# Second edge pass of a two-layer GNN: the steps of edges and node chunks as a list of places, with a second node chunk as a place of its own

## The chip, the cores and the metric

The kernel runs on one core of one Trainium2 chip. The metric is the device time of one execution in microseconds. Five engines run side by side, each through its own instructions in order, and wait for one another by semaphores: TensorE (PE, with its weight loads as PEld), VectorE (DVE), ScalarE (ACT), GpSimd (POOL) and SyncE (SP, which here only issues DMAs).

## What is computed

Two graph layers on 30,000 nodes with 128 features and 30,000 edges, sorted by their target `dst`. The first layer is a softmax-weighted sum over the edges, a batch norm and an ELU, with a residual and a layer norm; it gives `x1`. The second layer, in which the change lies, is:

```
edge_feat = concatenate([x[src], x[tgt]], axis=1)
h = relu(edge_feat @ W1 + b1)
w = sigmoid(h @ W2 + b2)[:, 0]
agg = segment_sum(w[:, None] * x[src], tgt, num_segments=30000)
attended = x + agg
out = (attended - mean) * rsqrt(var + eps) * gamma + beta      # over the features
return layernorm(x + out)
```

## The kernel before

The second layer runs as one pass over 60 edge steps and 60 node chunks. Edge step k takes 500 edges (four tiles of 125), node chunk c takes 500 nodes (four tiles of 125 rows). The sums `agg` are kept transposed in one SBUF table, `node_table`. Since the edges are sorted by target and lie thickest at small targets, `released(c, chunks)` gives, ahead of the run, the number of edge steps that must be in the table before chunk c is complete: 9 for chunk 0, 40 for chunk 24, 53 for chunk 44, 60 for chunks 56 to 59.

An edge step is spread over the engines with lags, in numbers of steps:

- SP, `map_load` (lag 0): the load of the step's relative targets to all partitions (`rel_scratch`, L449), then four loads of windows of `x1` (L458).
- POOL, `gather1` (lag 0): four indirect gathers of source rows (L576).
- DVE, `make_onehot` (lag 0, L1128), which needs `rel_scratch`.
- PE, `turn_rows` (L691) and `expand` (lag 1, L667), `hidden_rows` (L781, L782) and `logit_rows` (lag 2, L788), `sum_rows` (lag 3, L799); ACT copies and applies relu and exp between them (L850, L853, L981, L986).
- DVE, `add_one`, `invert`, `pick_rows` (lag 2, L1292, L1295, L1303), and `add_sums` (lag 4, L1316), which adds into `node_table`. `sum_rows(k)` waits until the sums of step k-1 are added, so that PE cannot run further ahead of DVE.

A node chunk, with lags of its own:

- SP, `x1_load` three places ahead (L516). It waits for `attend` of the chunk three before, that is, for the chunk of the place at which it is issued. `out_store` (L519) comes three places behind.
- POOL, `add_beta` (lag 0, L621).
- PE, `attend` (lag 0, L807 and L809), into one of two PSUM banks during the edge pass and into any of the eight behind it.
- ACT, `square_rows` (L998) and `inverse_a` (L1005, L1007) at lag 0; `inverse_b` (L1012, L1014) and `norm_out` (L1020) at lag 2.
- DVE, `scale_rows` (L1325), `add_xb` (L1331), `stats_b` (L1335), `moments_b` (L1340) at lag 1 and `shift_b` (L1344) at lag 2.

The number of 128-wide blocks that a step's windows span, `blocks(k)`, is 1 up to step 21, 2 from 22 and 3 from 47. The order in which an engine takes the parts of edges and of chunks at one step is that of its list of stages. `node_steps` gives each chunk its step, and at most one chunk to a step:

```python
at = max(at + 1, released(c, chunks) + DRAIN - 1)
steps[at] = c
```

So chunk 0 stands at step 13 and chunk 22 at step 43; from there on the chunks are complete earlier than their turn comes, each step has one chunk, the last edge work is at step 63 with chunk 42, and chunks 43 to 59 follow alone, at steps 64 to 80. A second form of the pass, for edges that don't suit the windows, is in the program too and isn't taken on this input.

Of the kernel before, what the change touches and what calls it, by code (L numbers as in the profile page):

```python
# [43 lines left out]
TPC = 4  # L44
# [75 lines left out]
def node_steps(chunks):  # L120

    at, steps = -1, {}
    for c in range(chunks):
        at = max(at + 1, released(c, chunks) + DRAIN - 1)
        steps[at] = c
    return steps


def att_places(chunks, nodes):


    place, before = {}, {}
    last = {}
    for s in sorted(nodes):
        c = nodes[s]
        place[c] = ATT_BANK + c % 2 if s < chunks + DRAIN else c % 8
        before[c] = last.get(place[c], -1)
        last[place[c]] = c
    return place, before


def interleaved(chunks, nodes, *stages):
# [26 lines left out]
def gnn_two_layers(nc, x, src, dst, snorm, w_fc, gamma0, beta0, w1, b1, w2, b2, gamma1, beta1, out):  # L169
# [11 lines left out]
    NODES_NARROW, NODES_WIDE = node_steps(EC), {EC + DRAIN + c: c for c in range(EC)}  # L181
# [13 lines left out]
    with ExitStack() as ctx:  # L195
# [209 lines left out]
        def _(sp):  # L405
# [114 lines left out]
            def l1_loads(narrow):  # L520
                if narrow:
                    interleaved(EC, NODES_NARROW, ("edge", 0, map_load(L1)), ("node", -LOAD_AHEAD, x1_load), ("node", STORE_LAG, out_store))
                else:
                    pipeline(sp, EC, ESLOTS, (0, gate_load(L1, keep_dram, L1["y_ready"])))
                    wide_sums(L1, agg_dram, 1)
                    interleaved(EC, NODES_WIDE, ("node", -LOAD_AHEAD, x1_load), ("node", STORE_LAG, out_store))
# [6 lines left out]
        def _(pool):  # L533
# [93 lines left out]
            def l1_pool(narrow):  # L627
                if narrow:
                    interleaved(EC, NODES_NARROW, ("edge", 0, gather1), ("node", 0, add_beta))
                else:  # L630
                    staged_pass(L1, x1_dram, agg_dram, 2 * 16 * EC)
                    pool.wait_ge(wide_kept, 2 * NCH)
                    interleaved(EC, NODES_WIDE, ("node", 0, add_beta))
# [4 lines left out]
        def _(pe):  # L638
# [173 lines left out]
            def attend_narrow(c, u, i):  # L812
                pe.wait_ge(added, TPC * released(c, EC))
                attend(*att_places(EC, NODES_NARROW), c, u, i)
            def attend_wide(c, u, i):
                attend(*att_places(EC, NODES_WIDE), c, u, i)
            def l1_pe(narrow):
                if narrow:
                    interleaved(EC, NODES_NARROW, ("edge", 2, hidden_rows), ("edge", 1, turn_rows(L1, rows1)),
                                ("edge", 1, expand(L1)), ("node", 0, attend_narrow), ("edge", 2, logit_rows), ("edge", 3, sum_rows))  # L820
                else:
                    pipeline(pe, EC, ESLOTS, (2, hidden1), (3, turn_back(L1, lambda u: aggT[u])), (1, turn(L1)), (2, logit1))
                    wide_turn(L1, 1)
                    interleaved(EC, NODES_WIDE, ("node", 0, attend_wide))
# [7 lines left out]
        def _(act):  # L832
# [154 lines left out]
            def squares(nodes):  # L987
                place, _ = att_places(EC, nodes)
# [33 lines left out]
            def l1_act(narrow):  # L1022
                if narrow:
                    interleaved(EC, NODES_NARROW, ("edge", 2, relu_rows), ("node", 2, inverse_b), ("edge", 1, copy_in(L1, xsT1, xdT1, L1["product"], True)),
                                ("edge", 2, sigmoid_rows), ("node", 2, norm_out), ("node", 0, squares(NODES_NARROW)), ("node", 0, inverse_a))
                else:
# [5 lines left out]
                    interleaved(EC, NODES_WIDE, ("node", 2, inverse_b), ("node", 2, norm_out), ("node", 0, squares(NODES_WIDE)), ("node", 0, inverse_a))  # L1032
# [8 lines left out]
        def _(dve):  # L1041
# [275 lines left out]
            def scale_gamma(nodes):  # L1317
                place, _ = att_places(EC, nodes)
# [27 lines left out]
            def l1_dve(narrow):  # L1346
                if narrow:
                    dve.wait_ge(cols_zeroed, NCH)
                    interleaved(EC, NODES_NARROW, ("edge", 4, add_sums), ("edge", 0, make_onehot(L1)), ("node", 1, scale_gamma(NODES_NARROW)), ("node", 2, shift_b),
                                ("node", 1, add_xb), ("edge", 2, add_one), ("node", 1, stats_b), ("edge", 2, invert), ("node", 1, moments_b),  # L1350
                                ("edge", 2, pick_rows))
                else:
                    pipeline(dve, EC, ESLOTS, (2, step1))
                    dve.wait_ge(wide_kept, 2 * NCH)
                    interleaved(EC, NODES_WIDE, ("node", 1, scale_gamma(NODES_WIDE)), ("node", 2, shift_b), ("node", 1, add_xb), ("node", 1, stats_b), ("node", 1, moments_b))
# [25 lines left out]
```

## Time and profile before

| | |
|---|---|
| median of three runs | 1450.78 us (1449.79 to 1453.87) |
| profiled execution | 1452.0 us, of which 1450.1 us from its first to its last instruction |
| mean granted TensorE clock | 0.835 of full speed |
| busy: PE, DVE, ACT, POOL | 69%, 83%, 65%, 58% of the span |
| second edge pass | one-hot of step 0 at 856 us, of step 59 at 1321 us |
| node chunks alone | the last 17 chunks, scaled by DVE from 1363 to 1440 us |

A busy share is an average over stages with different limits. For this change only the stretch from edge step 44, at about 1180 us, to the end counts, and there the engines are read place by place. Times in the rows are counted from the first instruction.

### The profile page before, as it was taken

The page shows a single profiled execution, that of the slowest core. Times are in us where ns is not written, and L with a number is a line of the kernel's source. Part 1 is how long each engine was busy: PE and PEld are TensorE (multiplying, and loading weights), DVE is VectorE, ACT ScalarE, POOL GpSimd, SP SyncE. Part 2 cuts the span into 40 slices and gives each one's busy share as a digit, 9 for nine tenths or more (in the row PEclk, how much of TensorE's full clock was granted, in tenths as well). Part 3 has the DMA queues.
Part 4 walks back from the last instruction along what each step waited for, and adds up shares of the span by engine and source line. Part 5 has one row for each costly group of instructions (what it writes and reads, how often), then busy time and mean ns, then how long its engine had stood idle before and what let it go on. Part 6 is the DMA issues. An engine that isn't in the chain of part 4 may idle for free.

```text
span 1450.1 us, 23233 instructions
## 1 busy us (share of the span) xinstructions
PE 1001.2 (69%) x5382; PEld 756.2 (52%) x5382; DVE 1206.5 (83%) x3332; ACT 945.0 (65%) x2445; POOL 834.2 (58%) x653
## 2 busy tenths in 40 slices
PE   3667678878888872013333328889999999999652
PEld 2445456666666752002222216667777787787431
DVE  3899999999999994989999944467998888888765
ACT  9777777787777771028888833345556666555676
POOL 5877777777767600015544447888888777661221
PEclk9898999998899996555555559999999999999875
DMA  4433344444454403755565654446655666663332
GB/s 99 109 100 94 95 117 124 125 122 129 122 150 145 145 27 119 212 138 127 150 152 151 151 128 110 121 120 162 160 161 161 167 176 176 181 176 107 96 108 84
DMA packets 265481, 191.92 MB, mean 132 GB/s; under 512 B 43744, under 2 KB 251739, under 8 KB 265339
## 3 DMA queue, kind: packets, MB, share of 16 engines
q1 hardware_dynamic: 226939, 159.08, 40.4%
q0 software_dynamic: 38400, 31.28, 9.0%
q8 instruction: 48, 0.79, 0.2%
q14 instruction: 94, 0.77, 0.2%
HBM read 158.85 MB, written 30.90 MB: 131 GB/s over the span
## 4 chain that ended last, share of the span: by engine, by line
DVE 21%; PE 16%; POOL 8%; issue 7%; ACT 6%; DMA 5%; SPq 1%; DVEq 1%; ACTq 0%; POOLq 0%
POOL arena L576 7%; PE psum L799 4%; PE psum L667 4%; DMA arena<-rel_scratch 3%; DVE arena L1235 3%; DVE arena L1269 3%; DVE arena L1263 3%; ACT arena L1020 2%; DVE node_table L1211 2%; DVE arena L1325 2%; ACT arena L998 1%; PE psum L809 1%; DVE arena L1244 1%; PE psum L807 1%; PE psum L781 1%
## 5 line engine op out<-in xcount | busy, mean ns | idle before, releaser
L576 POOL DMA_INDIRECT arena<-in_x,idx_all x240 | 358.9, 1496 | 143.9 <-issue 75.5
L576 POOL DMA_INDIRECT arena<-x_scratch,idx_all x240 | 297.1, 1238 | 89.8 <-issue 79.1
L667 PE MATMUL psum<-arena 128*128 128x125 f32 x1776 | 221.4, 278 | 0.4 <-DMA arena<-x_scratch 0.4
L759 PE MATMUL psum<-ident,arena 128*120 128x128 f32 x250 | 66.1, 430 | 215.0 <-POOL arena L612 215.0
L667 PEld LDWEIGHTS psum<-arena 128*128 128x128 f32 x1776 | 211.1, 194 | 0.9 <-issue 0.8
L725 PE MATMUL psum<-arena 125*128 125x128 f32 (+2 forms) x532 | 134.6, 407 | 107.6 <-ACT arena L860 107.6
L612 POOL TENSOR_TENSOR arena<-arena 128x600 f32<-128x600 f32 x50 | 72.5, 1450 | 234.6 <-ACT arena L949 234.6
L759 PEld LDWEIGHTS psum<-ident,arena 128*120 128x120 f32 x250 | 45.8, 213 | 236.0 <-POOL arena L612 214.1
L725 PEld LDWEIGHTS psum<-arena 125*128 125x128 f32 x532 | 94.5, 218 | 130.9 <-ACT arena L860 118.7
L621 POOL TENSOR_TENSOR arena<-arena,be_row 125x512 f32<-125x512 f32 x60 | 76.3, 1272 | 124.9 <-DVE arena L1331 124.5
L1128 DVE TENSOR_SCALAR arena<-arena,win_f 128x500 f32<-128x500 f16 x222 | 105.8, 515 | 46.4 <-DMA arena<-rel_scratch 41.4
L1020 ACT ACTIVATE arena<-arena 125x128 f32<-125x128 f32 x240 | 98.7, 482 | 67.2 <-DVE arena L1344 67.2
L799 PE MATMUL psum<-arena 125*128 125x128 f32 (+2 forms) x532 | 115.6, 363 | 4.2 <-DVE node_table L1316 4.1
L1316 DVE TENSOR_TENSOR node_table<-psum,node_table 128x256 f32 (+2 forms) x240 | 96.5, 402 | 25.8 <-DVE node_table L1316 1.5
L691 PE MATMUL psum<-ident,arena 125*128 125x125 f32 x480 | 74.1, 277 | 51.2 <-DMA arena<-x_scratch,idx_all 39.8
L874 ACT COPY node_table<-psum 128x256 f32 (+2 forms) x240 | 84.7, 353 | 31.7 <-PE psum L725 11.9
L691 PEld LDWEIGHTS psum<-ident,arena 125*128 125x128 f32 x480 | 58.1, 144 | 89.1 <-DMA arena<-x_scratch,idx_all 54.4
L1303 DVE TENSOR_SCALAR arena<-iota_f,rel_col,gate 125x256 f32<-125x256 f32 (+2 forms) x240 | 92.8, 467 | 0.8
L799 PEld LDWEIGHTS psum<-arena 125*128 125x128 f32 x532 | 84.4, 196 | 14.4 <-DVE node_table L1316 4.6
L909 ACT ACTIVATE arena<-arena 128x500 f32<-128x500 f32 x60 | 37.3, 622 | 81.3 <-DVE arena L1157 81.3
L853 ACT COPY arena<-psum 128x500 f32<-128x500 f32 x120 | 70.1, 584 | 29.9 <-PE psum L667 29.9
L1325 DVE SCALAR_TENSOR_TENSOR arena<-psum,arena,g_row 125x128 f32<-125x128 f32 x240 | 67.1, 340 | 26.9 <-ACT arena L1007 26.9
(129 smaller groups left out, 2535.2 us busy)
## 6 DMA issues: line engine op xcount, KB each, us to landing
arena<-rel_scratch SPq DMA_DIRECT2D x120, 125.0 KB, 3.6
arena<-in_node_vec SPq DMA_DIRECT2D x50, 300.0 KB, 3.5
arena<-in_x SPq DMA_DIRECT2D x50, 300.0 KB, 4.0
x_scratch<-arena SPq DMA_DIRECT2D x50, 300.0 KB, 3.2
arena<-x_scratch SPq DMA_DIRECT2D x60, 250.0 KB
out<-arena SPq DMA_DIRECT2D x60, 250.0 KB
arena<-in_x SPq DMA_DIRECT2D x100, 128.0 KB
arena<-x_scratch SPq DMA_DIRECT2D x100, 128.0 KB
```

What stands on the lines that cost most here:

```text
L576: pool.indirect_dma_start(out=rows[u][0:ROWS, t, :], out_offset=None, in_=table, in_offset=bass.IndirectOffsetOnAxis(ap=idx_all[0:ROWS, k, ...
L667: mm = pe.matmul(banks[1][:, t * ROWS:(t + 1) * ROWS], L["windows"][v][:, (t * B + w) * D:(t * B + w + 1) * D], L["onehots"][v][:, at:at + ...
L691: mm = pe.transpose(banks[0][:, t * ROWS:(t + 1) * ROWS], rows[v][0:ROWS, t, :], ident[0:ROWS, 0:ROWS])
L725: mm = pe.matmul(psum[:, at + a:at + b], ends0[k % 2][0:ROWS, t, :], pick0[tile % PICKS][:, a:b], start=True, stop=True)
L759: mm = pe.transpose(psum[0:NPART, at:at + D], relu_c[u][:, j * NPART:(j + 1) * NPART], ident[:, :])
L799: mm = pe.matmul(psum[:, at + a:at + b], rows1[k % ROW_SLOTS][0:ROWS, t, :], pick1[tile % PICKS][:, a:b], start=True, stop=True)
L874: act.copy(node_table[:, bass.ds(first, n)], psum[:, at:at + n]).then_inc(held, 1)
L1020: last = act.activation(fo[u][:, j, :], ft[c % MID_SLOTS][:, j, :], ACT.Identity, bias=mbB[:, u, j:j + 1], scale=rsB[:, u, j:j + 1])
L1128: last = dve.tensor_scalar(L["onehots"][v][:, w * CHUNK:(w + 1) * CHUNK], L["rel_t"][u][:, 0:CHUNK], win_f[:, at:at + 1], None, ALU.is_equal)
L1303: dve.tensor_scalar(pick1[tile % PICKS][:, 0:B * P], iota_f[0:ROWS, 0:B * P], rel_col[0:ROWS, tile:tile + 1], gate1[0:ROWS, u, t:t + 1], A ...
L1316: dve.tensor_tensor(into, psum[:, at:at + n], into, ALU.add).then_inc(added, 1)
L1325: last = dve.scalar_tensor_tensor(out=ft[c % MID_SLOTS][:, j, :], in0=bank[0:ROWS, j * D:(j + 1) * D], scalar=rsA1[:, u, j:j + 1], in1=g1_ ...
```

## The change

The dictionary from steps to chunks becomes a list of places. A place holds an edge step, a node chunk, or both. A chunk whose edges are in goes to the place of the edge step; if that has a chunk already, a place without an edge step follows for it. Lags of edge stages count edge steps, as before; lags of node stages count places.

```diff
+def plan_inside(chunks):
+    plan, c = [], 0
+    for step in range(chunks + DRAIN - 1):
+        plan.append([step, None])
+        while c < chunks and released(c, chunks) + DRAIN - 1 <= step:
+            if plan[-1][1] is not None:
+                plan.append([None, None])
+            plan[-1][1] = c
+            c += 1
+    return plan + [[None, c] for c in range(c, chunks)]
...
-    for s in range(0, max(nodes) + STORE_LAG + 1):
+    for p in range(len(plan) + STORE_LAG):
         for of, lag, fn in stages:
-            k = s - lag if of == "edge" else nodes.get(s - lag, -1)
+            if of == "edge":
+                step = plan[p][0] if p < len(plan) else None
+                k = -1 if step is None else step - lag
+            else:
+                k = plan[p - lag][1] if 0 <= p - lag < len(plan) else None
+                k = -1 if k is None else k
...
-            place[c] = ATT_BANK + c % 2 if s < chunks + DRAIN else c % 8
+            place[c] = ATT_BANK + c % 2 if p <= last_edge_step(plan) else c % 8
...
+    TAIL = [c for _, c in INSIDE[last_edge_step(INSIDE) + 1:]]
...
             def attend_narrow(c, u, i):
-                pe.wait_ge(added, TPC * released(c, EC))
-                attend(*att_places(EC, NODES_NARROW), c, u, i)
+                pe.wait_ge(added, TPC * (EC if c in TAIL else released(c, EC)))
+                attend(*att_places(INSIDE), c, u, i)
```

Both forms have 81 places. Up to edge step 43 with chunk 22 they are the same. From there the list reads (edge step/chunk, a dash where there is none):

```
43/22 -/23 44/24 45/25 46/26 -/27 47/28 48/29 49/30 -/31 50/32 51/33 -/34 52/35 53/36 -/37
54/38 -/39 55/40 56/41 -/42 57/43 -/44 58/45 59/46 -/47 60/48 -/49 61/50 -/51 62/52 -/53 63/54
-/55 -/56 -/57 -/58 -/59
```

Twelve chunks (23, 27, 31, 34, 37, 39, 42, 44, 47, 49, 51, 53) stand alone between edge steps, and five instead of 17 stand behind the last edge step. The line numbers of the changed kernel are 20 higher than those above (L807 becomes L827).

On PE, an edge place before the change, and the next one's start. L781 and L782 are `hidden_rows`, L691 `turn_rows`, L667 `expand`, L807 and L809 `attend`, L788 `logit_rows`, L799 `sum_rows`:

```order
L781 MATMUL psum<-arena,w1_sb 128x500
L782 MATMUL psum<-arena,w1_sb 128x500
L691 MATMUL psum<-ident,arena 128x125 x4
L667 MATMUL psum<-arena 128x125 x12
L807 MATMUL psum<-arena,ident 125x512
L809 MATMUL psum<-center,node_table 125x128 x4
L788 MATMUL psum<-w2_col,arena 125x1 x4
L799 MATMUL psum<-arena 128x384
```

The same place of PE in the changed kernel at edge step 53 with chunk 36, from `attend` on, and the place of chunk 37 behind it, up to the next `hidden_rows`:

```order
L827 MATMUL psum<-arena,ident 125x512
L829 MATMUL psum<-center,node_table 125x128 x4
L808 MATMUL psum<-w2_col,arena 125x1 x4
L819 MATMUL psum<-arena 128x384
L819 MATMUL psum<-arena 128x128
L819 MATMUL psum<-arena 128x256 x2
L819 MATMUL psum<-arena 128x128
L819 MATMUL psum<-arena 128x384
L827 MATMUL psum<-arena,ident 125x512
L829 MATMUL psum<-center,node_table 125x128 x4
L801 MATMUL psum<-arena,w1_sb 128x500
```

`attend` of a chunk that used to stand 17 places later or less now runs between `sum_rows` of one edge place and `hidden_rows` of the next.

On SP before the change, a load of `rel_scratch` (L449) always had one `x1_load` (L516) and one `out_store` (L519) ahead of it:

```order
L458 DMA arena<-x1_scratch 128x384
L516 DMA arena<-x1_scratch 125x4x128
L519 DMA out_0<-arena 125x4x128
L449 DMA arena<-rel_scratch 128x500
L451 TENSOR_LOAD first_row
```

On SP in the changed kernel, at a place without an edge step (L536 is `x1_load`, L539 `out_store`, L469 the `rel_scratch` load of the next edge step):

```order
L478 DMA arena<-x1_scratch 128x384
L536 DMA arena<-x1_scratch 125x4x128
L539 DMA out_0<-arena 125x4x128
L536 DMA arena<-x1_scratch 125x4x128
L539 DMA out_0<-arena 125x4x128
L469 DMA arena<-rel_scratch 128x500
```

The `rel_scratch` load of the edge step behind a chunk alone stands behind that chunk's `x1_load`, which waits for its `attend` on PE, and behind a second store.

On DVE in the changed kernel, around a chunk alone (L1323 is `pick_rows`, L1345 `scale_rows`, L1364 `shift_b`, L1351 `add_xb`, L1355 `stats_b`, L1360 `moments_b`, L1326 the start of `add_sums`):

```order
L1323 TENSOR_SCALAR arena<-iota_f,rel_col,gate1 125x384 x4
L1345 SCALAR_TENSOR_TENSOR arena<-psum,arena,g1_row 125x128 x4
L1364 SCALAR_TENSOR_TENSOR arena<-arena 125x4
L1351 TENSOR_TENSOR arena<-arena 125x512
L1355 BN_STATS arena<-arena 125x6 x4
L1360 BN_AGGR arena<-arena 125x2 x4
L1326 TENSOR_LOAD first_row
```

Before the change `add_sums` of the next edge step stood right behind `pick_rows`; now five node groups stand between them at such a place.

## Rows read from the trace of the kernel before

**Rows 1.** Busy time by window; columns us, PE, PEld, DVE, ACT, POOL, clock, DMA, GB/s.

```profile
1131.00:1213.00 82.00, 81.95 (x497) 65.10 (x496) 73.36 (x261) 54.23 (x200) 59.57 (x49) 1.00 0.64 172
1240.00:1330.00 90.00, 90.00 (x560) 71.10 (x559) 77.55 (x249) 50.86 (x182) 44.45 (x36) 1.00 0.60 165
1354.70:1425.60 70.90, 42.09 (x160) 28.45 (x160) 46.95 (x211) 55.33 (x240) 19.01 (x15) 0.78 0.36 107
```

**Rows 2.** Timeline of PE, one edge place; columns start, duration, instruction.

```profile
1286.01 1.00 PE L781 MATMUL psum<-arena,w_sb 128*128 128x500 f32 x2
...
1290.80 1.02 PE L807 MATMUL psum<-arena,ident 125*125 125x512 f32 x2
1291.66 1.04 PE L809 MATMUL psum<-center,node_table 128*125 128x128 f32 x8
1292.53 0.93 PE L788 MATMUL psum<-w_col,arena 128*125 128x1 f32 x8
1293.32 2.85 PE L799 MATMUL psum<-arena 125*128 125x384 f32 x12
1296.02 1.00 PE L781 MATMUL psum<-arena,w_sb 128*128 128x500 f32 x2
```

**Rows 3.** Timeline of DVE, one edge place; in brackets idle time before it.

```profile
1287.24 2.63 DVE L1316 TENSOR_TENSOR node_table<-psum,node_table 128x384 f32 x4
1291.36 1.26 DVE L1128 TENSOR_SCALAR arena<-arena,win_f 128x500 f32<-128x500 f16 x3 [1.49 <-DMA arena<-rel_scratch]
1292.54 1.12 DVE L1325 SCALAR_TENSOR_TENSOR arena<-psum,arena,g_row 125x128 f32<-125x128 f32 x4
1293.57 0.15 DVE L1344 SCALAR_TENSOR_TENSOR arena<-arena 125x4 f32<-125x4 f32 x1
...
1297.22 2.62 DVE L1316 TENSOR_TENSOR node_table<-psum,node_table 128x384 f32 x4
1300.29 1.43 DVE L1128 TENSOR_SCALAR arena<-arena,win_f 128x500 f32<-128x500 f16 x3 [0.45 <-DMA arena<-rel_scratch]
```

**Rows 4.** Timeline of DVE where chunks stand alone.

```profile
1358.49 1.12 DVE L1325 SCALAR_TENSOR_TENSOR arena<-psum,arena,g_row 125x128 f32<-125x128 f32 x4 [1.49 <-ACT arena L1007]
1359.54 0.15 DVE L1344 SCALAR_TENSOR_TENSOR arena<-arena 125x4 f32<-125x4 f32 x1
...
1363.23 1.13 DVE L1325 SCALAR_TENSOR_TENSOR arena<-psum,arena,g_row 125x128 f32<-125x128 f32 x4 [1.49 <-ACT arena L1007]
...
1438.99 1.12 DVE L1325 SCALAR_TENSOR_TENSOR arena<-psum,arena,g_row 125x128 f32<-125x128 f32 x4 [1.49 <-ACT arena L1007]
```

**Rows 5.** Timeline of SP, and all rel_scratch loads from 1130 to 1330 us.

```profile
1292.73 0.32 SPq L516 DMA_DIRECT2D arena<-x_scratch  x1
1293.10 0.74 SPq L519 DMA_DIRECT2D out<-arena  x1
1293.89 3.04 SPq L449 DMA_DIRECT2D arena<-rel_scratch  x1
...
L449 SPq DMA_DIRECT2D arena<-rel_scratch x21: 2987/3553/5079, 1131.5 to 1313.8; - x21
...
DMA to landing us min/median/max: 7.1/7.3/7.7
```

**Rows 6.** Timeline of ACT, the relu of an edge place.

```profile
1297.89 0.68 ACT L981 ACTIVATE arena<-psum,cols 128x500 f32<-128x500 f32 x1 [0.66 <-PE psum L782]
```

**Rows 7.** Timeline of POOL and of DVE where `add_beta` and `add_one` meet.

```profile
1303.70 1.26 POOL L621 TENSOR_TENSOR arena<-arena,be_row 125x512 f32<-125x512 f32 x1 [0.68 <-DVE arena L1331]
...
1303.80 1.19 DVE L1292 TENSOR_SCALAR gate<-gate 125x4 f32<-125x4 f32 x1 [0.25 <-ACT gate L986]
...
1294.37 0.16 DVE L1292 TENSOR_SCALAR gate<-gate 125x4 f32<-125x4 f32 x1
```

**Rows 8.** Timeline of DVE in the last edge places, without one-hots and picks.

```profile
1346.63 1.12 DVE L1325 SCALAR_TENSOR_TENSOR arena<-psum,arena,g_row 125x128 f32<-125x128 f32 x4
...
1351.22 2.62 DVE L1316 TENSOR_TENSOR node_table<-psum,node_table 128x384 f32 x4 [1.01 <-PE psum L799]
1353.77 1.12 DVE L1325 SCALAR_TENSOR_TENSOR arena<-psum,arena,g_row 125x128 f32<-125x128 f32 x4
```

More of the change, by code:

```diff
@@ L117, in released, with plan_behind, last_edge_step, att_places @@
     return min(chunks, 1 + math.ceil(math.sqrt(chunks * (c + 1))))
[L120 to L135, printed above, removed]
-        place[c] = ATT_BANK + c % 2 if s < chunks + DRAIN else c % 8
-        before[c] = last.get(place[c], -1)
-        last[place[c]] = c
+def plan_inside(chunks):
[8 more added lines that the diff above has]
+    return plan + [[None, c] for c in range(c, chunks)]
+def plan_behind(chunks):
+    return [[None, None]] * LOAD_AHEAD + [[None, c] for c in range(chunks)]
+def last_edge_step(plan):
+    return max((p for p, (step, _) in enumerate(plan) if step is not None), default=-1)
+def att_places(plan):
+    place, before, last = {}, {}, {}
+    for p, (_, c) in enumerate(plan):
+        if c is not None:
+            place[c] = ATT_BANK + c % 2 if p <= last_edge_step(plan) else c % 8
+            before[c] = last.get(place[c], -1)
+            last[place[c]] = c
     return place, before
-def interleaved(chunks, nodes, *stages):
-    for s in range(0, max(nodes) + STORE_LAG + 1):
+def interleaved(chunks, plan, *stages):
+    for p in range(len(plan) + STORE_LAG):
         for of, lag, fn in stages:
-            k = s - lag if of == "edge" else nodes.get(s - lag, -1)
+            if of == "edge":
[4 more added lines that the diff above has]
+                k = -1 if k is None else k
             if 0 <= k < chunks:
@@ L521, in l1_loads @@
                 if narrow:
-                    interleaved(EC, NODES_NARROW, ("edge", 0, map_load(L1)), ("node", -LOAD_AHEAD, x1_load), ("node", STORE_LAG, out_store))
+                    interleaved(EC, INSIDE, ("edge", 0, map_load(L1)), ("node", -LOAD_AHEAD, x1_load), ("node", STORE_LAG, out_store))
                 else:
@@ L1023, in l1_act @@
                 if narrow:
-                    interleaved(EC, NODES_NARROW, ("edge", 2, relu_rows), ("node", 2, inverse_b), ("edge", 1, copy_in(L1, xsT1, xdT1, L1["product"], True)),
-                                ("edge", 2, sigmoid_rows), ("node", 2, norm_out), ("node", 0, squares(NODES_NARROW)), ("node", 0, inverse_a))
+                    interleaved(EC, INSIDE, ("edge", 2, relu_rows), ("node", 2, inverse_b), ("edge", 1, copy_in(L1, xsT1, xdT1, L1["product"], True)),
+                                ("edge", 2, sigmoid_rows), ("node", 2, norm_out), ("node", 0, squares(INSIDE)), ("node", 0, inverse_a))
                 else:
@@ L1031, in l1_act @@
                                                                  engine=mybir.EngineType.Activation))
-                    interleaved(EC, NODES_WIDE, ("node", 2, inverse_b), ("node", 2, norm_out), ("node", 0, squares(NODES_WIDE)), ("node", 0, inverse_a))
+                    interleaved(EC, BEHIND_ALL, ("node", 2, inverse_b), ("node", 2, norm_out), ("node", 0, squares(BEHIND_ALL)), ("node", 0, inverse_a))
             for u in range(NSLOTS):
```

26 lines of the change are left out of this document (13 added, 13 removed).

## The prediction, made before the changed kernel was run

> **What bounds the kernel now.** The busy time by window comes first. From 1240 to 1330 us, where each place has an edge step of three blocks and a chunk, PE is busy 90.00 of 90.00 us at full clock, DVE 77.55, ACT 50.86; with two blocks (1131 to 1213 us) PE is at 81.95 of 82.00 [rows 1]. A busy matmul row alone would not prove a bound, so the timeline of PE is next: `hidden_rows` starts at 1286.01 and again at 1296.02, each group starting where the one before it has issued. An edge place of three blocks is 10.01 us of PE work [rows 2]. DVE takes the same 9.98 us per place, but 1.49 of it is a wait for `rel_scratch`, so its own work is 8.49 us and it has about 1.5 us to spare [rows 3]. The edge pass is PE's, with DVE close behind.
>
> Behind the last edge step no engine is full: DVE 46.95, ACT 55.33 and PE 42.09 of 70.90 us [rows 1]. The timeline of DVE shows why. `scale_rows` starts at 1358.49, 1363.23 and so on to 1438.99, every 4.74 us, each time 1.49 us after DVE fell idle, released by ACT's `inverse_a` [rows 4]. It is a ring over two engines: `scale_rows` and then `shift_b` on DVE (1.05 us from start to start), then `norm_out`, the squares and `inverse_a` on ACT until the next `scale_rows` (1359.54 to 1363.23, 3.69 us). Of the 4.74 us DVE works 3.25. The 17 chunks there take some 80 us.
>
> **What the change does to it.** It removes no instruction and adds none. Twelve chunk places leave the tail: 12 x 4.74 = 56.9 us off the end of the path. Ahead of place 43 nothing differs. The question is what the same twelve places cost between edge steps. I price one place with a chunk alone by each engine.
>
> PE: `attend` is 0.86 + 0.87 us (1290.80 to 1291.66 to 1292.53) [rows 2]. So 1.73 us is the floor of the price while PE is the bound. That the chunks' sums are in the table costs no wait: chunk c stands at an edge step of at least `released(c)` + 4, and the `sum_rows` of the preceding edge place has already waited for as many sums.
>
> DVE: 3.25 us more [rows 4], of which the edge places around it can give 1.5 us each. Where two edge places go with one such place, DVE needs 2 x 8.49 + 3.25 = 20.2 us and PE 2 x 10.01 + 1.73 = 21.8: PE still sets the pace. In the runs of one edge place and one chunk alone, DVE needs 11.74 and PE 11.74: level. ACT has 3.69 + some for `inverse_b` against a place at which it works 5.7 of 10 us, and is not full.
>
> The waits: SP. Its next `rel_scratch` load now stands behind the lone chunk's `x1_load`, which waits for that chunk's `attend`. Before, from the end of `attend` (1292.53) to the start of that load (1293.89) took 1.36 us and from there to the start of the one-hot (1300.29) 6.40 us, 7.76 together [rows 2, 3, 5]. Loads whose landing is known took 7.3 us in place of 6.40 [rows 5], which makes it 8.7. Counting from the end of `logit_rows` at 0: `sum_rows` 2.70, lone `attend` 1.73 [rows 2], then 7.76 or 8.7: the one-hot starts at 12.2 to 13.1. From the one-hot to `shift_b` is 2.21 us (1291.36 to 1293.57) and 3.69 to the next `scale_rows` [rows 3, 4]; the picks are done at about the same time (1291.36 to 1297.22, 5.86). Then the lone place makes one turn of the ring, 4.74; then comes relu on ACT, 0.68 [rows 6], and `logit_rows` on PE, 0.79 [rows 2]. That is two pairs: 12.2 + 5.90 + 4.74 + 0.68 + 0.79 = 24.3, or 25.2. A pair of edge place and lone place so takes 12.2 to 12.6 us in a run, and a lone place there costs 12.2 - 10.0 = 2.2 to 2.6. I take 2.5.
>
> For a lone place with at least two edge places ahead I take 2.0: PE's 1.73 and a remainder for the DVE that arrives later. Such are seven (behind edge steps 43, 46, 49, 51, 53, 56, 59); three are second in a run (behind 54, 57, 60). Behind 61 and 62 PE has no `expand` and the ring bounds: before, a place of this kind took 7.14 us (1346.63 to 1353.77) with a wait of 1.01 us for PE in it [rows 8]. Behind 61 the picks still cover ACT's half of the ring, so I take DVE's 3.25; behind 62 a whole turn less the wait, 4.74 - 1.01 = 3.7.
>
> Sum: 7 x 2.0 + 3 x 2.5 + 3.25 + 3.7 = 28.5 us given back. 56.9 - 28.5 = 28.4 us gained. The rows are of an execution of 1452.0 us, 1.2 above the median of 1450.78: 1452.0 - 28.4 = 1423.6, and beside the median 1422.4 us.
>
> **What else moves.** The new `attend_narrow` wait of chunks 55 to 59 asks for all sums. It only bears on chunk 55; the last `add_sums` ends 2.6 us into the last edge place [rows 8], ahead of where ACT asks for that chunk's squares. Behind this wait on PE stand only chunk matmuls. I cost it at nothing, at most one place, 4.7 us, if it is not covered. The extra `x1_load` and `out_store` on SP are 1.1 us beside a place in which SP mostly waits; they are in the 1.36 us above once, and for the second store I keep 0.7 us in the range. DMA is at 0.60 of its time [rows 1].
>
> `add_beta` of POOL moves into the edge pass with its chunk. Where it ran (1303.70, for 1.26 us), DVE's `add_one` took 1.19 us in place of 0.16 [rows 7]. If each moved `add_beta` cost DVE 1.03 us, that would count in full only where DVE or the ring is the bound, five places: 5 us. It is in the upper end, not in the sum. The Trainium skill (SBUF — State Buffer, Who interferes with whom) says that GpSimd and VectorE share one pair of ports and that an instruction holding it blocks the other for its whole length; by that every lone place could cost those 1.03 us, and the sum would be 12 us smaller. The two rows agree with the rule in kind, but rows 4 show the same engines side by side for 17 chunks without such a stretch.
>
> **Bounds.** Below: the ten places ahead of edge step 61 at 1.73 and the last two at 2.2 together leave 56.9 - 21.7 = 35 us, 1416. Above: the one-hot's lateness taken in full at each lone place. After a lone place it starts 12.2 to 13.1 after `logit_rows`, before at 1300.29 - 1293.32 = 7.0 [rows 2, 3]: 5.2 to 6.1 later, less the 1.5 us of DVE's slack, 3.7 to 4.6 a place. At 4.1 for ten places plus the last two, 48 us are given back and 9 are gained: 1442.
>
> **The rivals.**
> A, forecast (0.76): 1412 to 1434.
> B, `rel_scratch` late (0.12). DVE pays the lateness at each lone place, and PE then waits at `sum_rows` for `added`: 1434 to 1446. For it: DVE waits for this load even now [rows 3]. Against: PE's next edge place needs the one-hot only one place later, and DVE's spare 1.5 us take it up over two edge places.
> C, no change (0.05). A lone place takes a full turn of the ring, 4.74 us, wherever it stands: 56.9 back, 1451. Against: in the edge place the picks cover ACT's half (3.65 of 3.69 us, 1293.57 to 1297.22) [rows 3, 4], and two banks let PE run on.
> D, slower (0.04). PE's clock. At half clock an edge place is 20 us in place of 10, so each microsecond at half clock loses half of one; from 57 us of it among the 160 us from place 43 on, the gain is gone. In the tail, where PE was busy 42.09 of 70.90 us, the clock was 0.78 [rows 1]. Against: in a run PE would still work 11.74 of 12.4 us, and it held 1.00 at full work [rows 1]. The Trainium skill (TensorE: Matmul & The Clock Gate, HAM oscillation — how this bites in real kernels) warns that a matmul loop with a wait for data in each turn falls back to half clock each time. By it the runs, where PE waits some 0.7 us a pair, would be the places to lose; the trace agrees with it only for the tail.
> The rest (0.03) is a gain beyond 1412.
>
> **Numbers.** A difference of 0.3%, 4.4 us, is about what a measurement here tells from none. A, B up to 1446 and the rest give faster 0.91, same 0.05, slower 0.04. The likeliest is A's 1422; its own range is 1412 to 1434. The range for 8 in 10 takes the lower bound with 2 us of spread and most of B: 1414 to 1438.
>
> **What would show it.** In the changed kernel's trace: DVE's `scale_rows` every 4.74 us for five chunks at the end, not 17; PE busy over 0.93 of the stretch of edge steps 44 to 60 at full clock; pairs of places at 12.2 to 12.6 us from edge step 53 on. B shows as DVE waits of over 2 us for `rel_scratch` with PE waits at L819; C as DVE waits for ACT inside the edge pass; D as a granted clock under 0.95 there. The forecast fails if lone places cost more than 3.7 us on average, or if the tail's period changes.

## The result and the profile after

The changed kernel took 1441.67 us (median of 5 runs, 1438.29 to 1443.91) against 1450.78 us before (median of 5 runs by then, the same as of the first three). The ratio is 0.9932, with a 95% interval of 0.9910 to 0.9953: faster by 9 us, where 28 were forecast. The time lies 4 us above the range given, 1414 to 1438. The profiled execution took 1441.67 us, 1439.7 of them from its first to its last instruction.

The tail did what was forecast. `scale_rows` on DVE in the changed kernel, for chunks 54, 55 and 59 (line numbers are 20 higher than before):

```profile
1404.93 1.13 DVE L1345 SCALAR_TENSOR_TENSOR arena<-psum,arena,g_row 125x128 f32<-125x128 f32 x4 [1.49 <-ACT arena L1027]
1409.67 1.13 DVE L1345 SCALAR_TENSOR_TENSOR arena<-psum,arena,g_row 125x128 f32<-125x128 f32 x4 [1.49 <-ACT arena L1027]
...
1428.59 1.13 DVE L1345 SCALAR_TENSOR_TENSOR arena<-psum,arena,g_row 125x128 f32<-125x128 f32 x4 [1.49 <-ACT arena L1027]
```

Chunks 54 to 59 follow one another every 4.73 us, each with the wait of 1.49 us for ACT of [rows 4]. Twelve such turns are gone from there.

They were paid for between the edge steps. The one-hots of edge steps 43 and 59 on DVE, first in the kernel before:

```profile
1172.04 0.87 DVE L1128 TENSOR_SCALAR arena<-arena,win_f 128x500 f32<-128x500 f16 x2 [0.84 <-DMA arena<-rel_scratch]
...
1321.02 1.26 DVE L1128 TENSOR_SCALAR arena<-arena,win_f 128x500 f32<-128x500 f16 x3 [1.41 <-DMA arena<-rel_scratch]
```

and in the changed kernel:

```profile
1171.64 1.20 DVE L1148 TENSOR_SCALAR arena<-arena,win_f 128x500 f32<-128x500 f16 x2 [0.34 <-DMA arena<-rel_scratch]
...
1354.52 1.25 DVE L1148 TENSOR_SCALAR arena<-arena,win_f 128x500 f32<-128x500 f16 x3
```

The same 16 edge steps took 149.0 us and now take 182.9, that is 33.9 us more. Eight lone places lie between (a lone place is one with a chunk and no edge step), so one costs 4.2 us where 2.0 to 2.5 were forecast, and 4.74 are saved for it. For these eight the forecast gave back 6 x 2.0 + 2 x 2.5 = 17.0 us, so 16.9 us of the miss lie here. From the one-hot of step 59 to the end the profiled executions took 129.1 us before and 85.2 now, 43.9 less of the 56.9 that leave the tail; the last four lone places so cost 13.0 us together, against 11.5 in the forecast.

The busy time by window of the changed kernel (columns as in [rows 1]), and who waited for whom from 1177 to 1360 us (us in total, how often, the longest), DVE first, then PE, SP and POOL:

```profile
1177.00:1360.00 183.00, 171.46 (x1016) 132.92 (x1015) 151.28 (x542) 115.99 (x449) 103.36 (x84) 0.98 0.60 166
```

```profile
DVE arena L1148 <- DMA arena<-rel_scratch: 18.0, 9, 3.2
...
PE psum L808 <- ACT arena L1001: 3.6, 5, 1.2
PE psum L827 <- DVE arena L1345: 3.2, 2, 2.5
PE psum L819 <- DVE node_table L1336: 3.0, 5, 1.2
...
SPq L536 <- PE psum L829: 39.3, 13, 6.8
...
SPq L539 <- ACT arena L1040: 2.6, 1, 2.6
...
POOL arena L641 <- DVE arena L1351: 62.2, 17, 7.1
```

Neither PE nor DVE is full any more: 171.5 and 151.3 of 183 us. PE's share of 0.94, at a clock of 0.98, nearly passes for the forecast's sign ("PE busy over 0.93" at full clock), so that sign could hardly tell the forecast from what happened. One pair, edge step 53 with chunk 36, lone chunk 37 and edge step 54, shows the ring that sets the pace. First SP, then DVE, then PE of the changed kernel:

```profile
1284.77 1.20 SPq L536 DMA_DIRECT2D arena<-x_scratch  x1
1286.02 2.82 SPq L539 DMA_DIRECT2D out<-arena  x1
1288.90 2.36 SPq L469 DMA_DIRECT2D arena<-rel_scratch  x1
1292.15 1.93 SPq L478 DMA_DIRECT2D arena<-x_scratch  x4
...
1299.91 0.27 SPq L536 DMA_DIRECT2D arena<-x_scratch  x1
1300.22 2.10 SPq L539 DMA_DIRECT2D out<-arena  x1
1302.38 2.62 SPq L469 DMA_DIRECT2D arena<-rel_scratch  x1
```

```profile
1294.82 1.26 DVE L1148 TENSOR_SCALAR arena<-arena,win_f 128x500 f32<-128x500 f16 x3 [3.10 <-DMA arena<-rel_scratch]
1296.00 1.12 DVE L1345 SCALAR_TENSOR_TENSOR arena<-psum,arena,g_row 125x128 f32<-125x128 f32 x4
...
1309.38 0.87 DVE L1148 TENSOR_SCALAR arena<-arena,win_f 128x500 f32<-128x500 f16 x2 [2.05 <-DMA arena<-rel_scratch]
```

```profile
1283.70 1.04 PE L829 MATMUL psum<-center,node_table 128*125 128x128 f32 x8
...
1297.27 1.09 PE L827 MATMUL psum<-arena,ident 125*125 125x512 f32 x2 [2.52 <-DVE arena L1345]
1298.19 1.68 PE L829 MATMUL psum<-center,node_table 128*125 128x128 f32 x8
1299.67 1.87 PE L801 MATMUL psum<-arena,w_sb 128*128 128x500 f32 x2
```

The lone `attend` ends at 1284.6. SP issues `x1_load`, `out_store` and then the `rel_scratch` load at 1288.90, 4.3 us later, where it was 1.36 before [rows 5]; the one-hot starts at 1294.82, 10.2 us after `attend`, where it was 7.76. Behind that late one-hot stands `scale_rows` (1296.00), which frees the PSUM bank of the next lone `attend`. That `attend` has to wait for it (2.52 us) and ends at 1299.7; SP issues its two DMAs and the next `rel_scratch` load behind it, and the next one-hot comes at 1309.38. A pair takes 14.6 us. The waits of [rows 3] for the same load were 1.49 and 0.45 us.

PE's clock has a small part in it. Up to its wait PE had 1.00; from 1297.3 to 1301.3 us the granted clock was 0.64, and the matmuls at 1298.19 and 1299.67 took 1.68 and 1.87 us in place of 1.04 and 1.00, the second nearly as at the lower of PE's two levels (1.2 in place of 2.4 GHz) throughout. Over the whole window the clock was 0.98, so I estimate that some 2% of 183 us, at most 4 us, were lost to it.

### The profile page after: what moved, and what is told of

Read it like the earlier page. It is cut to its first block, busy times and chain, and to the rows that moved or that the text cites. A ratio compares the mean times of both kernels' runs of the same rounds, so it can differ in the third digit from the quotient of the medians.

```text
span 1439.7 us, 23233 instructions
## 1 busy us (share of the span) xinstructions
PE 991.9 (69%) x5382; PEld 749.7 (52%) x5382; DVE 1205.4 (84%) x3332; ACT 942.9 (65%) x2445; POOL 834.5 (58%) x653
## 4 chain that ended last, share of the span: by engine, by line
DVE 22%; PE 11%; DMA 8%; issue 7%; POOL 7%; ACT 3%; SPq 3%; DVEq 1%; ACTq 0%; POOLq 0%
DMA arena<-rel_scratch 7%; POOL arena L596 6%; DVE arena L1255 3%; DVE arena L1289 3%; PE psum L819 3%; DVE arena L1283 3%; DVE node_table L1231 2%; DVE arena L1345 2%; PE psum L687 2%; SPq L539 1%; DVE arena L1264 1%; DVE arena L1235 1%; DVE arena L1272 1%; PE psum L829 1%; DVE node_table L1336 1%
## 5 line engine op out<-in xcount | busy, mean ns | idle before, releaser
L745 PE MATMUL psum<-arena 125*128 125x128 f32 (+2 forms) x532 | 138.6, 415 | 109.9 <-ACT arena L880 109.9
L745 PEld LDWEIGHTS psum<-arena 125*128 125x128 f32 x532 | 97.7, 223 | 135.1 <-ACT arena L880 121.0
L1040 ACT ACTIVATE arena<-arena 125x128 f32<-125x128 f32 x240 | 98.8, 482 | 96.9 <-DVE arena L1364 96.9
L819 PE MATMUL psum<-arena 125*128 125x128 f32 (+2 forms) x532 | 118.0, 369 | 9.3 <-DVE node_table L1336 9.2
L1323 DVE TENSOR_SCALAR arena<-iota_f,rel_col,gate 125x256 f32<-125x256 f32 (+2 forms) x240 | 97.5, 486 | 0.7
L819 PEld LDWEIGHTS psum<-arena 125*128 125x128 f32 x532 | 85.5, 198 | 20.2 <-DVE node_table L1336 10.2
L1158 DVE TENSOR_SCALAR arena<-iota_f,end_col 125x256 f32<-125x256 f32 (+2 forms) x240 | 80.2, 399 | 3.5 <-PE psum L745 3.4
```

Source lines behind the costliest of these rows:

```text
L745: mm = pe.matmul(psum[:, at + a:at + b], ends0[k % 2][0:ROWS, t, :], pick0[tile % PICKS][:, a:b], start=True, stop=True)
L819: mm = pe.matmul(psum[:, at + a:at + b], rows1[k % ROW_SLOTS][0:ROWS, t, :], pick1[tile % PICKS][:, a:b], start=True, stop=True)
L1040: last = act.activation(fo[u][:, j, :], ft[c % MID_SLOTS][:, j, :], ACT.Identity, bias=mbB[:, u, j:j + 1], scale=rsB[:, u, j:j + 1])
L1158: dve.tensor_scalar(pick0[tile % PICKS][:, 0:B * P], iota_f[0:ROWS, 0:B * P], end_col[0:ROWS, tile:tile + 1], None, ALU.is_equal).then_inc ...
L1323: dve.tensor_scalar(pick1[tile % PICKS][:, 0:B * P], iota_f[0:ROWS, 0:B * P], rel_col[0:ROWS, tile:tile + 1], gate1[0:ROWS, u, t:t + 1], A ...
```

## The experiments

Theories are numbered as they came up. Theory 1: the order of SP's queue sets the pace, by the ring one-hot, `scale_rows`, lone `attend`, `x1_load`, `out_store`, `rel_scratch` load. Theory 2: a lone place takes a whole turn of DVE and ACT wherever it stands (rival C). Theory 3: DMAs in many small pieces are what is late behind SP (theory 4: bytes are). Theory 5: most of the gain comes from the last three lone places. Theory 6: DVE is the next bound. Ratios are to the kernel before, with their 95% intervals.

**The `rel_scratch` load one step ahead.** A new stage with lag -1 loads the relative targets of step k+1, in the old place in the queue:

```diff
-interleaved(EC, INSIDE, ("edge", 0, map_load(L1)), ("node", -LOAD_AHEAD, x1_load), ...
+interleaved(EC, INSIDE, ("edge", -1, rel_ahead(L1)), ("edge", 0, window_load(L1)), ("node", -LOAD_AHEAD, x1_load), ...
```

> The changed kernel, with the load of rel_scratch issued one edge step earlier on SP (in its old position in the queue, for step k+1 in place of k), the window loads unmoved. Theory 1: in the changed kernel a pair of edge place and lone place takes 14.6 us because of a ring through SP: one-hot, scale_rows, lone attend (which waits for the PSUM bank), x1_load, out_store, rel_scratch load, next one-hot. With the load a step ahead the ring is cut: DVE no longer waits for rel_scratch (under 2 us in all from 1177 us on), pairs take 11.8 to 12.6 us, eight of them save 16 to 22 us: 1420 to 1426 us. Theory 2, that a lone place costs a turn of the ring of DVE and ACT (4.7 us) wherever it stands: the one-hot no longer waits, DVE waits for ACT in its place, and the time stays at 1438 to 1444 us.

Measured: 1440.79 us, 0.9926 (0.9902 to 0.9951), no gain over the changed kernel. DVE's wait for the load was gone, but the waits of PE and SP in this kernel from 1177 to 1350 us were these:

```profile
PE psum L710 <- DMA arena<-x_scratch: 10.7, 4, 3.6
...
SPq L485 <- DVE arena L1171: 10.5, 4, 3.2
SPq L562 <- ACT arena L1063: 10.4, 10, 2.4
```

L485 is the earlier load, L710 is `expand`, which needs the step's window loads. These still stood behind a lone chunk's two DMAs, and now they were what came late: issued from 1215.43 us, they held up the `expand` at 1222.47 by 3.56 us. The row for L485 names DVE's one-hot, but the one-hot that the code asks for there (three steps before the one it loads) had ended long before, and in the timeline the issue starts right behind the store's; I take no cause from that row. The wait had moved, not gone; against theory 1 as I had put it this is a miss.

**The same in the kernel before.**

> The kernel before, with the load of rel_scratch issued one edge step earlier as in the first of these kernels. There DVE waited for this load 13.3 us in all from 1177 to 1360 us, but PE was busy without a gap. If PE sets the pace of the edge pass, these waits cost nothing beyond the two-block part: 1444 to 1451 us. If the ring through SP sets it already before the change, 1436 to 1442 us.

Measured: 1450.43 us, 0.9993 (0.9976 to 1.001). The waits of DVE for this load before the change cost nothing; PE set the pace.

**`x1_load` two places ahead.** `LOAD_AHEAD = 2` in place of 3.

> The changed kernel, with LOAD_AHEAD 2 in place of 3: x1_load is issued two places ahead, so that it waits for attend of the chunk of the place before and not of its own place. out_store stays between it and the rel_scratch load, and waits for norm_out of the edge place. Theory 1 (ring through SP): the link over the lone attend (2.5 us of scale to end of attend) goes, the link over norm_out takes its place, some 1 us shorter: pairs at 13 to 14 us, 1428 to 1437 us, provided that x1_load two places ahead is early enough where chunks stand alone (9.5 us). Theory 2 (a turn of DVE and ACT for each lone place): no change, 1438 to 1444 us.

Measured: 1432.13 us, 0.9877 (0.9854 to 0.9901). Inside its range: the link over the lone `attend` was worth 9.5 us, and theory 2 falls, since this edit touches no work of DVE or ACT.

**`out_store` ahead of `x1_load` on SP.**

```diff
-("node", -LOAD_AHEAD, x1_load), ("node", STORE_LAG, out_store))
+("node", STORE_LAG, out_store), ("node", -LOAD_AHEAD, x1_load))
```

> The changed kernel, with out_store ahead of x1_load at each place of SP. At a lone place the issue of the store took 2.1 to 2.8 us of SP between the end of attend and the rel_scratch load; here it is issued while SP would wait for attend. Theory 1 (ring through SP): the ring loses these 2.1 to 2.8 us, pairs go from 14.6 to about 12.2 us, 1422 to 1430 us. Theory 2 (a turn of DVE and ACT for each lone place): no change, 1438 to 1444 us.

Measured: 1440.14 us, 0.9935 (0.9916 to 0.9955), a miss. SP's waits in it:

```profile
SPq L539 <- ACT arena L1040: 23.3, 7, 4.7
SPq L536 <- PE psum L829: 6.0, 9, 1.9
```

The store came first and now waited for `norm_out` (L1040), up to 4.7 us, where that wait had been 2.6 us in all, and DVE still waited 22.6 us for `rel_scratch`.

**Windows first, the next `rel_scratch` load behind them, LOAD_AHEAD 2.** The edit to the list of SP, cut to its start; `x1_load` and `out_store` follow as before:

```diff
-("edge", 0, map_load(L1)), ("node", ...
+("edge", 0, window_load(L1)), ("edge", -1, rel_ahead(L1)), ("node", ...
```

> The changed kernel with LOAD_AHEAD 2, and on SP the window loads of a step first and the rel_scratch load of the next step behind them. Then nothing that DVE or PE needs in the next place stands behind the chunk's two DMAs that were issued for the same place. With rel_scratch alone ahead the window loads came late in its place (PE waited 10.7 us for them) and nothing was gained; with LOAD_AHEAD 2 alone 10 us were. Theory 1 (the order of SP's queue is the ring): both waits go, pairs near 12.4 us, 1420 to 1427 us. Theory 3 (the queue has no more to give): 1429 to 1435 us, as with LOAD_AHEAD 2 alone.

Measured: 1429.92 us, 0.9855 (0.9829 to 0.9881). No one-hot from step 43 to 59 waited for its load, and yet only 2 us came beside LOAD_AHEAD 2 alone, which the two intervals do not tell from none. The time is in the range that theory 3 gave, not in that of theory 1; why, the runs with less work for DVE show below. By its median this is the fastest kernel that computes the whole.

**The store issued by ACT.** `out_store` leaves the list of SP; on ACT:

```diff
+("edge", 2, sigmoid_rows), ("node", STORE_LAG, act_store), ("node", 2, norm_out)
```

> The changed kernel, with out_store issued by ACT, ahead of norm_out, where ACT waits for DVE. SP keeps all loads. If the time of SP in issuing is what counts (its sequencer), a store less of 1 to 3 us ahead of each rel_scratch load gives pairs of 12.5 to 13 us and 1424 to 1432 us. If the DMA engines behind it are what counts, the issue only gets slow in another place: under 4 us of gain, 1437 to 1443 us. Theory 2: no change.

Measured: 1433.39 us, 0.9881 (0.9857 to 0.9905), 8 us below the changed kernel, 1.4 above the range given. DVE waited 8.1 us for `rel_scratch` from 1177 to 1340 us, where the changed kernel waited 16.1. What SP has to issue and to wait for counts: moving one store off it gives nearly as much as `LOAD_AHEAD = 2`.

**Fewer, larger pieces.** A partition holds four neighbouring rows of a chunk:

```diff
-x1_dram[...].rearrange("(j p) f -> p j f", p=ROWS)      # out the same
+x1_dram[...].rearrange("(p j) f -> p j f", p=ROWS)
-node_table[:, c * CHUNK + j * ROWS:c * CHUNK + (j + 1) * ROWS]
+node_table[:, c * CHUNK + j:(c + 1) * CHUNK:TPC]
```

> The changed kernel, with the rows of a chunk laid out so that a partition holds four neighbouring rows: x1_load and out_store then move 125 pieces of 2 KB each in place of 500 of 512 bytes, the same bytes; attend reads its columns of node_table with a stride of four. Theory 3: what holds the pairs at 14.6 us is the queue behind SP. At a lone place two more DMAs of 500 small pieces are issued; where they follow one another SP takes 2 to 4 us for each in place of 0.3 to 0.7, and the rel_scratch and window loads stand behind them. With a quarter of the pieces this goes: pairs near 12.4 us, 1420 to 1430 us. Theory 4, bytes and not pieces hold the queue: no change, 1436 to 1444 us. Theory 2 (a lone place costs a turn of DVE and ACT): no change either.

> The same layout in the kernel before. There SP had 3 to 9 us to spare in an edge place and the pass was PE's. Theory 3: the gain is small, under 6 us, 1445 to 1451 us; in the tail nothing waits for these DMAs. If the gain is as large as in the changed kernel, the layout helps anywhere and says little of the change.

Measured: 1461.18 us, 1.0064 (1.0045 to 1.0082), and in the kernel before 1476.88 us, 1.0185 (1.0158 to 1.0211). Both miss every range given: they are slower, for a reason outside either theory. PE in the first of them, with L829 at 1.87 us where [rows 2] has 1.04 for the same eight matmuls:

```profile
1307.56 1.02 PE L827 MATMUL psum<-arena,ident 125*125 125x512 f32 x2
1308.41 1.87 PE L829 MATMUL psum<-center,node_table 128*125 128x128 f32 x8
```

The strided read of the table costs 0.83 us a chunk. What the runs say of the queue is in SP and DVE of the same kernel:

```profile
1310.32 0.26 SPq L536 DMA_DIRECT2D arena<-x_scratch  x1
1310.63 0.33 SPq L539 DMA_DIRECT2D out<-arena  x1
1311.02 0.35 SPq L469 DMA_DIRECT2D arena<-rel_scratch  x1
1312.22 2.79 SPq L478 DMA_DIRECT2D arena<-x_scratch  x4
```

```profile
1304.77 1.28 DVE L1148 TENSOR_SCALAR arena<-arena,win_f 128x500 f32<-128x500 f16 x3 [1.09 <-DMA arena<-rel_scratch]
...
1319.64 1.26 DVE L1148 TENSOR_SCALAR arena<-arena,win_f 128x500 f32<-128x500 f16 x3 [2.31 <-DMA arena<-rel_scratch]
```

SP issues the pair in 0.7 us in place of 4.1, and the load stands 0.7 us behind `x1_load`. But it was used 8.6 us after its issue (1311.02 to 1319.64), against 5.9 in the changed kernel. From `x1_load` to one-hot it is 9.3 us against 10.1: what SP no longer waits for is mostly waited for in the DMA queue. Over all 16 such loads from 1177 to 1360 us, from issue to landing took 8.2 us at the median (at most 11.5), against 7.0 (at most 7.3) in the changed kernel, and DVE waited 20.4 us for them against 18.0. Theory 3, as one of pieces, explains little of it; that bytes in flight do is argued, not shown.

**The change in two parts.** Lone places only from edge step 60 on, and only up to 59:

```diff
             if plan[-1][1] is not None:
+                if step < 60 or plan[-1][0] is None:      # the other part: step >= 60
+                    break
                 plan.append([None, None])
```

> Part of the change alone: the list of places, but a second chunk gets a place of its own only from edge step 60 on, where PE has no expand left: three lone places (behind edge steps 60, 61, 62) in place of twelve. From the changed kernel's trace a pair of edge place and lone place takes 10.7 to 11.3 us there, against 7.1 to 9.9 for the edge place and 4.7 for the lone chunk before: 3.4 + 1.25 + 1.2 = about 6 us of gain. Theory 5: more than half of the change's 9 us come from these three places: 1443 to 1447 us. If instead each lone place gives the same (9 us over twelve), the three give 2 us: 1448 to 1450 us.

> The other part alone: lone places only up to edge step 59, nine of them. In the changed kernel's trace each of these costs 4.2 us in the edge pass against 4.74 behind it. Theory 5: nine places give 9 x 0.5 = 4 to 5 us: 1445 to 1448 us. If each lone place gives the same (9 us over twelve): 7 us, 1443 to 1445 us. Neither part should be slower than before.

Measured: 1449.16 us, 0.9978 (0.9964 to 0.9992), for three lone places, and 1444.41 us, 0.9951 (0.9935 to 0.9967), for nine. Both lie in the ranges for equal shares. Theory 5 is not borne out (it asked for more than 0.34% from the three; the interval reaches 0.36%): the parts give 0.22% and 0.49%, about 1.1 and 0.8 us a place, and together 0.71%, as the whole (0.68%). My split from one profile gave the last three places 6 us; they give 3.

**All three edits of the queues**, LOAD_AHEAD 2, windows first with `rel_scratch` a step ahead, and the store on ACT, in the changed kernel and in the one before:

> The changed kernel with all three edits of the queues: LOAD_AHEAD 2, windows first and the next step's rel_scratch load behind them on SP, out_store issued by ACT. Each alone or in a pair gave 8 to 12 us below the changed kernel. If the order behind SP is what ate the forecast gain, DVE no longer waits for rel_scratch, SP no longer for ACT, pairs get to 12.4 us and the time to 1418 to 1426 us, near the first forecast. If the DMA engines themselves are the limit by now: 1427 to 1432 us, as with LOAD_AHEAD 2 and the windows first.

> The same three edits of the queues in the kernel before, with one chunk to a place. Theory 1 and 3: there SP and the loads had time to spare in each place, so the edits give 0 to 6 us, 1445 to 1451 us, and the change is worth 20 us or more once the queues are in order. Rival: the edits give before as much as after (10 us or more, 1441 us or less); then they say nothing about the lone places.

Measured: 1431.47 us, 0.986 (0.9845 to 0.9874), and 1447.90 us, 0.9979 (0.9966 to 0.9993). With the same queues the list of places is worth 16.4 us in place of 9. The edits gain 10 us in the changed kernel and 3 in the one before, so the rival of equal gains falls; but the 20 us or more that I expected of the change did not come. The changed kernel with them is above the range for the queues (1418 to 1426) and in the one that I gave for DMA engines at their limit. Its trace speaks against that limit: from 1177 to 1340 us neither a one-hot nor PE waited for a load, and SP waited 31 us for PE to free a slot for the windows. DVE of it, the one-hots of edge steps 54 and 55, and its busy time:

```profile
1284.34 1.26 DVE L1174 TENSOR_SCALAR arena<-arena,win_f 128x500 f32<-128x500 f16 x3
...
1296.22 3.17 DVE L1174 TENSOR_SCALAR arena<-arena,win_f 128x500 f32<-128x500 f16 x3
```

```profile
1177.00:1340.00 163.00, 159.10 (x955) 124.78 (x954) 153.25 (x510) 111.78 (x428) 102.57 (x82) 0.98 0.63 179
```

This pair took 11.88 us, DVE's own 11.74 of the forecast and next to nothing more. The one-hots of steps 43 and 59, first in the kernel before with the edits, then in the changed one with them:

```profile
1166.97 1.25 DVE L1154 TENSOR_SCALAR arena<-arena,win_f 128x500 f32<-128x500 f16 x2
...
1314.31 1.25 DVE L1154 TENSOR_SCALAR arena<-arena,win_f 128x500 f32<-128x500 f16 x3
```

```profile
1169.72 1.23 DVE L1174 TENSOR_SCALAR arena<-arena,win_f 128x500 f32<-128x500 f16 x2
...
1342.34 1.25 DVE L1174 TENSOR_SCALAR arena<-arena,win_f 128x500 f32<-128x500 f16 x3
```

That is 147.3 and 172.6 us, 3.2 us for a lone place in place of 4.2. DVE is busy 153 of 163 us, but part of that is not its work. The picks in the same kernel, then `add_beta` on POOL:

```profile
1311.19 2.58 DVE L1349 TENSOR_SCALAR arena<-iota_f,rel_col,gate 125x384 f32<-125x384 f32 x4
1324.25 2.57 DVE L1349 TENSOR_SCALAR arena<-iota_f,rel_col,gate 125x384 f32<-125x384 f32 x4
1337.22 2.68 DVE L1349 TENSOR_SCALAR arena<-iota_f,rel_col,gate 125x384 f32<-125x384 f32 x4
```

```profile
1311.77 1.39 POOL L664 TENSOR_TENSOR arena<-arena,be_row 125x512 f32<-125x512 f32 x1 [0.28 <-DMA arena<-x_scratch]
...
1324.46 1.36 POOL L664 TENSOR_TENSOR arena<-arena,be_row 125x512 f32<-125x512 f32 x1 [0.37 <-DMA arena<-x_scratch]
...
1337.24 1.27 POOL L664 TENSOR_TENSOR arena<-arena,be_row 125x512 f32<-125x512 f32 x1 [4.16 <-DMA arena<-x_scratch]
```

Each time `add_beta` runs beside the picks, the four take 2.6 us; 1.6 is their usual time. The one-hot at 1296.22 above, 3.17 us in place of 1.26, had an `add_beta` beside it too (1297.81 to 1299.10).

These meetings come with the edits of the queues. In the changed kernel `add_beta` waited for DVE's `add_xb` (L1351; 62.2 us in the POOL row of its waits) and so mostly ran beside `stats_b`, which kept its 0.87 us. With `LOAD_AHEAD = 2` it mostly waited for its `x1_load` (37.6 of 42.6 us of its waits from 1177 to 1340 us) and fell where that landed. A pick of 384 columns then took 0.62 us on average in place of 0.49, one of 256 columns 0.70 in place of 0.47, and a 128 x 500 piece of a one-hot 0.56 in place of 0.51. Over the 40, 20 and 42 of them in the window I estimate 12 us of DVE's time. The prediction had such stretches in no term of its sum. The three queue edits with `LOAD_AHEAD = 3` kept, which could tell what these stretches cost, were not run.

**Less work for DVE.** `add_xb` adds 16 of 128 columns and `stats_b` reads 32 of 128, so the output is not the reference's:

```diff
-dve.tensor_tensor(ft[c % MID_SLOTS], ft[c % MID_SLOTS], fxb[u], ALU.add)
+dve.tensor_tensor(ft[c % MID_SLOTS][:, :, 0:16], ft[c % MID_SLOTS][:, :, 0:16], fxb[u][:, :, 0:16], ALU.add)
-last = dve.bn_stats(stB[:, u, j, :], ft[c % MID_SLOTS][:, j, :])
+last = dve.bn_stats(stB[:, u, j, :], ft[c % MID_SLOTS][:, j, 0:32])
```

> The changed kernel with the three edits of the queues, and less work for VectorE in each chunk: add_xb adds only 16 of 128 columns and the second layer norm's statistics are taken from 32 of 128 columns, so the output is not the reference's. That is some 0.4 + 0.4 us less of each chunk's 3.25. Theory 6: with the queues in order VectorE is the bound of the places from edge step 43 on (it was busy 153 of 163 us there), pairs of edge place and lone place go from 11.9 to 13.0 us towards TensorE's 11.7, edge places towards 8 to 10: 1417 to 1424 us from 1431. Rival: what holds the pairs is still the loads; then it gains no more than in the kernel before.

> The same less work of VectorE in the kernel before with the three edits of the queues. There TensorE sets the pace from about 1160 us on and the ring of VectorE and ScalarE sets it behind the edge pass, and neither add_xb nor the statistics are in that ring. VectorE gains only in the two-block places ahead of that, some 20 of them, 0.2 to 0.5 us each: 1438 to 1445 us from 1448. Theory 6 wants the difference between this kernel and the changed one to grow from 17 to 20 us or more; the rival wants it unchanged.

Measured: 1417.17 us, 0.977 (0.9745 to 0.9796), and 1443.32 us, 0.9945 (0.9927 to 0.9964). The distance between the two lists grew from 16.4 to 26.2 us, as theory 6 wants. The busy time of the changed one:

```profile
1177.00:1340.00 163.00, 162.43 (x1002) 127.87 (x1001) 144.81 (x520) 113.17 (x439) 97.71 (x78) 1.00 0.61 176
```

And its one-hots of steps 43 and 59:

```profile
1161.51 1.10 DVE L1174 TENSOR_SCALAR arena<-arena,win_f 128x500 f32<-128x500 f16 x2
...
1328.25 2.26 DVE L1174 TENSOR_SCALAR arena<-arena,win_f 128x500 f32<-128x500 f16 x3
```

PE is full again. The 16 edge steps take 166.7 us, against 150.0 in the kernel before with the same edits (1160.90 to 1310.94): 2.1 us for a lone place, as in the forecast. One rival is that the edit only moved `add_beta` away from DVE's work; it falls, since the stretches were as long, only elsewhere (a one-hot piece took 0.72 us on average in place of 0.56, `shift_b` 0.56 in place of 0.15). The clock rose from 0.98 to 1.00, by the estimate above a small part of the 14 us. The distance of 26 us is near the 28 of the forecast, but between two kernels that do less than the reference; no kernel that computes the whole got there.

## Why the prediction was wrong, by its own steps

**The bound before** was read rightly: PE full, DVE's waits for `rel_scratch` idle time without cost (moving the load changed nothing, 0.9993).

**What leaves the tail**, 12 x 4.74 us, was right: the turn there is 4.73 us, as before.

**The price of a lone place** is the step that failed: "For a lone place with at least two edge places ahead I take 2.0", and 2.5 in a run. Measured: 4.2 on average over eight of them, 33.9 us where the sum had 17.0. One term under it was mis-sized and one link was missing. The term is the way through SP. I took 1.36 us from `attend` to the start of the `rel_scratch` load, as in an edge place, and kept the second store's 0.7 us "in the range", of whose bounds it is no term; "a place in which SP mostly waits" hid that its DMAs issue one behind the other at a lone place. It was 4.3, and 10.2 us to the one-hot in place of 7.8 to 8.7. The link that I left out is this: the late one-hot delays `scale_rows`, which holds the PSUM bank of the next lone `attend`. That closes the ring in one pair, 14.6 us, where my path needed two pairs for 24.3 and never came back to SP. I had also let DVE's spare 1.5 us absorb the lateness at places with two edge places ahead; it did so only in part. From one-hot to one-hot across a lone place it took 13.3 to 15.1 us there too, where I had reckoned with 12; the edge places between caught up some of it, at 7.5 to 8.9 us each.

**My own upper bound** had the price: "3.7 to 4.6 a place", at 4.1 for ten places a time of 1442 us. The range then stopped at 1438, since I gave little weight to the lateness being paid in full.

**Rival B**, "`rel_scratch` late", with 0.12, is what happened: its 1434 to 1446 us hold the time, and DVE waits of over 2 us were there. One part of its mechanism was off: PE waited 3.0 us in all for `added` at `sum_rows`, and its longest wait was that for the bank of `attend`, 2.5 us, which B does not name. It deserved far more weight, since [rows 3] showed DVE at the edge of this load in each place before anything was moved behind more queue.

**The level of DVE and PE** (11.74 us each in a pair) was right, and it is the second part of the miss. A bound that is level with another leaves no room: with the queues in order a pair of three-block places takes 11.9 us at best and 13.0 where POOL's `add_beta` meets the picks. The price of a lone place went from 4.2 us to 3.2 with the queues in order and to 2.1 with less work for DVE as well, so in these runs the way through SP and DVE's fullness have about equal parts in the excess. `add_beta` I had put outside the sum and, as I wrote, into "the upper end"; the bounds have no term for it either. The row of the forecast that spoke against it, the tail without such a stretch, was right and misled me: there `add_beta` runs beside `stats_b` (1407.00 beside 1406.89), and not beside picks.

**Rival C** falls by the runs that changed only loads and stores and gained 8 to 12 us. **D**: the clock was 0.98 from 1177 to 1360 us, above the 0.95 that I had named as its sign. In the pair shown it fell behind PE's wait in the ring, and over the window it cost at most some 4 us, as estimated above. `attend_narrow`'s wait for all sums cost nothing that shows: `scale_rows` of chunks 54 to 59 keeps its 4.73 us.

## What to carry to other kernels

When work is moved from an idle tail into a full stage, price it on every engine's queue, the DMA-issuing one first: what stands behind it there, and which buffer its consumer gives back, since that link closes the ring. A wait that costs nothing before a change is a place to look first for what the change will cost. An edit that mends one wait can move another engine's work: compare the durations of the same instructions, and not only the waits. If two engines come out level on paper, expect the loss to lie in what makes either a little longer.

## What the runs showed of the hardware

In the changed kernel SP took 0.3 us at the median to issue a chunk's load of 500 pieces of 512 bytes (0.26 to 2.6), 1.3 for a store of the same size (0.26 to 2.8), and 2.2 to 4.6 for the `rel_scratch` load behind them. With 125 pieces of 2 KB all three took 0.3 to 0.4 us at the median, but the `rel_scratch` load landed later, 8.2 us behind its issue in place of 7.0 (medians from 1177 to 1360 us). Weights read from the table with a stride of four elements made eight matmuls of 128 x 128 take 1.87 us in place of 1.04. VectorE's four picks took 1 us longer when GpSimd's `add_beta` ran beside them (2.6 in place of 1.6), while `stats_b` beside it kept its 0.87.
